# Mixture stage moved into the attention's block, with its first four expert units between the last scores

## The chip, the cores and the metric

The kernel runs on one core of a Trainium2 chip. The metric is the device time of one execution in microseconds (us); lower is better.

Engines are named as in the profile: PE (TensorE, matmuls; PEld are its weight loads), DVE (VectorE), ACT (ScalarE), POOL (GpSimd), and SP (SyncE, which issues all DMAs of this kernel). Each engine works through its own instructions in order and waits for the others at semaphores.

## What is computed

The input x has 4096 tokens of 256 numbers. Four residual layers follow one another, each on the layer-normalised x:

```
x = x + attention(layernorm(x))        # causal softmax, 16 heads of 16
x = x + mixture(layernorm(x))          # 8 experts 256 -> 256, gate keeps the best 2
x = x + nystrom(layernorm(x))          # 64 landmarks, Gaussian kernel, a linear solve
x = x + layernorm(x) @ sign(W).T
```

The mixture computes, for every token, `sum_e gate[e] * (x @ W_e + b_e)`, where the gate is a softmax over the two largest of eight logits. The kernel multiplies all eight experts and weights them afterwards.

## The kernel before

**Tiles.** Tokens are cut into 8 tiles (`NT`) of 512 (`T`), each of four 128-row parts (`SUB`). The heads are cut into four groups of four. There are 32 attention tiles n = 0 to 31 (`ORDER`): group 0 goes through the token tiles upwards, group 1 downwards, group 2 upwards, group 3 downwards. The last eight, n = 24 to 31, are thus token tiles 7, 6, ... 0 of group 3.

**Attention** (`attend`) is one block. `project_order()` and `attend_order()` write one list of steps, and every engine walks the same list and picks what is its own. Steps are: `load` (x from DRAM), `stats`/`apply` (layer norm on DVE), `turn` (transposes), `q`, `v`, `rest` (projections), `store` (parts of q, k, v to DRAM and back as head groups), `m` and `d` (matmuls whose maxima DVE takes, through a ring of four PSUM banks), `t` (the row maxima turned into rows of the query operand), `s` (a score matmul of 512 columns, exponentiated by ACT into `pb`, with three PSUM banks between them) and `a` (a chunk's four heads times v, summed in one bank). After a tile's last `a`, ACT copies the sums to `ob` and SP stores them to DRAM (`attn_sums`). The last 150 or so score steps have no maxima beside them: DVE is through.

**Mixture** (`mix`) starts after a barrier of all engines. A first block loads the softmax denominators of all tiles (`inv_den`), inverts them in one DVE instruction, stores them, and loads the weights. Then ten blocks follow, `step(-1)` to `step(8)`, each closed by a barrier of all engines. A step works on the experts of tile i, the start of tile i+1 and the finish of tile i-1:

- start: SP loads `den_c`, `o_c`, `x_c`; POOL multiplies `o_c` by `den_c` (line 1085); PE projects (`w_out`, line 942); DVE adds the residual and takes the norm's statistics; POOL and ACT finish the norm (`xn_c`, line 131); PE transposes and takes gate logits (line 949); DVE ranks the logits; PE spreads the gates over the biases (lines 956 and 962).
- experts: 16 units, each of two experts for one 128-row part: PE makes 128x512 results (line 979) in one of three banks, DVE adds both to `x_c` (lines 1036 and 1040).
- finish: the next layer norm, its transposes (`xn3t`, line 139) and the landmark rows (line 968).

At the head of a step the engines copy what the step before prepared (`x_next`, `xt_next`, `gate_next`) into the buffers that the experts read (lines 1076, 1093, 1026).

**Nystrom** (`nystrom`) is a block of its own after a barrier; the diff changes nothing in it.

## Time and profile before

| | us |
|---|---|
| time, median of 3 runs | 2548.16 (2547.36 to 2548.8) |
| profiled execution, its own time | 2544.62 |
| span of that execution (first to last instruction) | 2542.9 |
| PE busy / DVE busy / ACT busy / POOL busy | 2349.5 / 1898.4 / 1442.8 / 281.9 |
| mean granted TensorE clock, share of full speed | 0.957 |

The span is shared out by three stages: setup and attention to 1729, the mixture to 2162, Nystrom to the end at 2543. Busy shares are means over stages with different limits, so the rows below are read stage by stage. A number in square brackets at the end of a timeline row is the engine's idle time before it and what ended it.

### The profile page before, as it was taken

To read this page: it belongs to the slowest core of one execution; us is meant where nothing else is said; L and a number is where in the kernel's file an instruction comes from. 1 tells how busy PE (TensorE), PEld (TensorE's weight loads), DVE (VectorE), ACT (ScalarE), POOL (GpSimd) and SP (SyncE) were. 2 spreads that over 40 slices of the span, in tenths; PEclk is the share of its full clock that TensorE was granted. 3 is DMA by queue.
4 is the path that set the end of the run, shared out by engine and by line. 5 is a ranking of instruction groups with operands and counts; after the bars stand their busy time and mean duration, and the time that the engine had idled before them with its cause. 6 is when DMAs were issued, how large, how long until landed. Compare 5 with 4: busy or idle time off the path is not lost. (4 is left out here: it accounts for less than half of the span.)

```text
span 2542.9 us, 37820 instructions
## 1 busy us (share of the span) xinstructions
PE 2349.5 (92%) x13660; PEld 1025.6 (40%) x13660; DVE 1898.4 (75%) x4142; ACT 1442.8 (57%) x2852; POOL 281.9 (11%) x406
## 2 busy tenths in 40 slices
PE   5779999999999999999999999983899888899898
PEld 3442333333333433333333333322444444566455
DVE  4678898888888889998888988601455555788675
ACT  2333777777777776777777777771111111576553
POOL 3221000000000001000000000001011110000453
PEclk8887999999999999999999999996899999999999
DMA  4562210001101103110000000002110100000001
GB/s 143 175 191 77 58 40 27 10 11 32 32 7 33 37 22 94 33 32 11 2 10 12 6 5 5 6 9 79 35 40 25 49 25 1 1 2 1 1 26 42
DMA packets 93678, 91.89 MB, mean 36 GB/s; under 512 B 10416, under 2 KB 80960, under 8 KB 93504
## 3 DMA queue, kind: packets, MB, share of 16 engines
q1 hardware_dynamic: 93504, 89.62, 11.6%
q8 instruction: 103, 1.69, 0.3%
q14 instruction: 71, 0.58, 0.1%
HBM read 55.37 MB, written 33.82 MB: 35 GB/s over the span
## 5 line engine op out<-in xcount | busy, mean ns | idle before, releaser
L807 DVE TENSOR_REDUCE mx<-ps 128x1 f32<-128x512 f32 (+3 forms) x2176 | 1234.4, 635 | 148.5 <-PE ps L667 145.9
L764 ACT ACTIVATE pb<-ps 128x512 f32<-128x512 f32 (+3 forms) x2304 | 1086.7, 587 | 433.5 <-PE ps L704 431.3
L704 PE MATMUL ps<-qb,kb 98*128 98x512 bf16 (+3 forms) x2304 | 797.8, 364 | 12.1 <-ACT pb L764 5.0
L667 PE MATMUL ps<-kb,qb 96*128 96x512 bf16 (+3 forms) x2176 | 753.0, 367 | 28.6 <-DVE mx L807 27.9
L719 PE MATMUL ps<-pb,vb 128*32 128x512 f32 (+2 forms) x4608 | 515.7, 565 | 0.8 <-POOL pb L849 0.8
L704 PEld LDWEIGHTS ps<-qb,kb 98*128 98x128 bf16 x2304 | 218.5, 97 | 391.0 <-ACT pb L764 226.7
L667 PEld LDWEIGHTS ps<-kb,qb 96*128 96x128 bf16 x2176 | 207.5, 98 | 353.3 <-DVE mx L807 202.3
L979 PE MATMUL ps<-w_e,xt_c 128*128 128x512 f32 x512 | 242.8, 623 | 21.9 <-ACT xt_c L1093 21.9
L849 POOL TENSOR_SCALAR_AFFINE_SELECT pb<-pb 128x512 f32<-128x512 f32 x128 | 81.2, 634 | 1452.9 <-ACT pb L764 1452.9
L719 PEld LDWEIGHTS ps<-pb,vb 128*32 128x32 f32 x4608 | 120.5, 109 | 236.2 <-issue 138.1
L979 PEld LDWEIGHTS ps<-w_e,xt_c 128*128 128x128 f32 x512 | 98.1, 199 | 139.5 <-issue 108.4
L1036 DVE SCALAR_TENSOR_TENSOR x_c<-ps,gate,x_c 128x256 f32<-128x256 f32 x120 | 57.7, 481 | 114.2 <-PE ps L979 113.7
L1452 DVE SCALAR_TENSOR_TENSOR w_inv<-col_inv,sc_inv,w_inv 128x64 f32<-128x64 f32 x512 | 106.1, 280 | 2.3
L810 DVE TENSOR_REDUCE mx<-ps 128x4 f32<-128x512 f32 x128 | 88.1, 688 | 11.5 <-PE ps L680 10.0
L633 PE MATMUL ps<-xt_a,w_qkv 128*128 128x512 f32 x128 | 70.1, 678 | 9.9 <-DVE rest L794 9.1
L909 DVE RECIPROCAL inv_den<-inv_den 128x512 f32<-128x512 f32 x1 | 3.4, 3353 | 98.8 <-DMA inv_den<-attn_sums 98.8
L131 ACT ACTIVATE xn_c<-x_next,off_c,rstd_c 128x256 f32<-128x256 f32 x32 | 16.6, 589 | 92.6 <-POOL off_c L124 92.6
L1254 PE MATMUL ps<-la,area 97*128 97x256 f32 x256 | 65.9, 403 | 1.3 <-ACT area L1581 1.3
L942 PE MATMUL ps<-w_out,o_c 128*128 128x256 f32 x128 | 37.3, 456 | 27.7 <-POOL o_c L1085 27.7
L131 ACT ACTIVATE fn_c<-x,foff_c,frstd_c 128x256 f32 (+1 forms) x32 | 16.6, 589 | 74.4 <-POOL foff_c L124 74.4
L1466 DVE RECIPROCAL area<-area 128x512 f32<-128x512 f32 x16 | 53.7, 3353 | 0.6
L1254 PEld LDWEIGHTS ps<-la,area 97*128 97x128 f32 x256 | 48.4, 199 | 7.2 <-ACT area L1581 1.5
(257 smaller groups left out, 1857.8 us busy)
## 6 DMA issues: line engine op xcount, KB each, us to landing
qb<-q_parts SPq DMA_DIRECT2D x192, 64.0 KB, 2.6
kb<-k_parts SPq DMA_DIRECT2D x192, 64.0 KB, 2.8
v_ones<-v_a SPq DMA_DIRECT2D x8, 1024.0 KB, 5.6
vb<-v_ones SPq DMA_DIRECT2D x32, 256.0 KB, 3.4
attn_sums<-ob SPq DMA_DIRECT2D x32, 256.0 KB, 2.2
q_parts<-part SPq DMA_DIRECT2D x24, 256.0 KB, 4.5
k_parts<-part SPq DMA_DIRECT2D x24, 256.0 KB, 2.7
x_a<-in_L_attn_x SPq DMA_DIRECT2D x8, 512.0 KB, 4.5
```

The costliest lines, as they stand in the source:

```text
L633: mm = pe.matmul(ps[:, o % 2, :], w[:, a, ic, c * P:(c + 1) * P], xt[:, i % 2, ic, :], start=(ic == 0), stop=(ic == DC - 1))
L667: pe.matmul(ps[:, bank, 0:wide], qb[0:KROWS, n % QSLOTS, j, s * P:(s + 1) * P], kb[g % 2][0:KROWS, j, b * T:b * T + wide], start=True, sto ...
L704: pe.matmul(ps[:, u % SSLOTS, o:T], kb[g % 2][0:SROWS, j, c * P:(c + 1) * P], qb[0:SROWS, n % QSLOTS, j, o:T], start=True, stop=True).then ...
L719: mm = pe.matmul(ps[32 * j:32 * j + 32, AV, o:T], vb[g % 2][:, c, 32 * j:32 * j + 32], pb[:, q % PSLOTS, j, o:T], start=(c == 0), stop=(q ...
L764: act.activation(pb[:, q % PSLOTS, j, o:T], ps[:, u % SSLOTS, o:T], ACT.Exp).then_inc(sem["probs"], 1)
L807: dve.tensor_reduce(mx[:, n % 2, j, s, at:at + 1], ps[:, bank, 0:wide], AX, ALU.max).then_inc(sem["max_used"], 1)
L810: dve.tensor_reduce(mx[:, n % 2, :, s, 0], ps[:, bank, :].rearrange("p (j n) -> p j n", j=G), AX, ALU.max).then_inc(sem["max_used"], 1)
L849: pool.affine_select(out=part, in_=part, pattern=[[0, G], [1, P]], compare_op=ALU.is_ge, fill=0.0, base=0, channel_multiplier=-1).then_inc ...
L979: mm = pe.matmul(ps[:, EP + n % EBANKS, :], xt[:, c, s * P:(s + 1) * P], we[:, c, e:e + 2, :].rearrange("p e n -> p (e n)"), start=(c == 0 ...
L1036: ch.link(dve.scalar_tensor_tensor(out=x1[:, s, :], in0=bank[:, 0:D], scalar=gate[:, s, e:e + 1], in1=(x1n if n == 0 else x1)[:, s, :], op ...
L1254: mm = pe.matmul(ps[:, slot(("D", i, s)) + g // 2, (g % 2) * D:(g % 2 + 1) * D], ak[i % 2][0:LROWS, g, s * P:(s + 1) * P], laf[0:LROWS, g] ...
L1452: ins = dve.scalar_tensor_tensor(out=w[:, j, :], in0=col[:], scalar=sc[:, j:j + 1], in1=w[:, j, :], op0=ALU.mult, op1=ALU.add)
```

## The change

The mixture's blocks are gone. A class `Mix` holds the same operations as steps of the attention's list; `with_mix` puts those of token tile 7 (the first that group 3 ends) and the preparations of the next tile between steps of the attention, and appends the rest, `mix_order()`. There are no barriers between tiles, no copies at a tile's head (`x1`, `xt` and `gate` have two buffers each), and the tiles go 7, 6, ... 0. The denominators are fetched, inverted and stored by tile (a DVE reciprocal of 16x512 each) and no longer once for all. POOL's selects at the diagonal stand in the common list too. In the projection the loads of x stand up to two tiles earlier.

```diff
-    order = [("load", 0), ("load", 1), ("stats", 0), ("apply", 0), ("turn", 0, 0), ("turn", 0, 1), ("stats", 1), ("apply", 1)]
+    order = [("load", 0), ("load", 1), ("stats", 0), ("apply", 0), ("load", 2), ("turn", 0, 0), ("turn", 0, 1), ("stats", 1), ("apply", 1), ("load", 3)]
...
     for i in range(NT):
-        if i + 2 < NT:
-            order.append(("load", i + 2))
...
             order.append(("apply", i + 2))
+            if i + 4 < NT:
+                order.append(("load", i + 4))
...
+def mix_order():
+    order = []
+    for p in range(NT + 1):
+        more = p + 1 < NT
+        if more:
+            order.append(("mix", "in", p + 1))
+        for n in range(UNITS):
+            if p < NT:
+                order.append(("mix", "e", p, n))
+            if p and n == FINISH_NORM:
+                order.append(("mix", "fnorm", p - 1))
+            if p and n == FINISH_HOT:
+                order.append(("mix", "hot", p - 1))
+            if p and n == FINISH_TURN:
+                order.append(("mix", "fturn", p - 1))
+            if p + 2 < NT and n == FINISH_HOT:
+                order.append(("mix", "den", p + 2))
...
+                if more and n == at:
+                    order.append(("mix", kind, p + 1))
...
+def with_mix(order):
+    last = {n: order.index(("a", n, SUB * (t + 1) - 1)) for n, t in enumerate(ORDER)}
+    first = len(ORDER) - NT
+    ends = max(i for i, st in enumerate(order) if st[0] in ("m", "t", DIAGONAL))
+    put = {last[first - 1]: [("mix", "weights")], last[first + 1]: [("mix", "den", 0)], last[first + 3]: [("mix", "in", 0)],
+           last[first + 4]: [("mix", "den", 1)]}
+    scores = [i for i, st in enumerate(order) if st[0] == "s" and i > ends]
+    early = [("mix", "in", 1)] + [("mix", "e", 0, n) for n in range(E // 2)]
+    for item, at in zip(start_items(0) + early, (2, 8, 28, 36, 40, 44, 56, 64, 74, 80, 96, 112, 128)):
+        put.setdefault(scores[at], []).append(item)
...
+        elif kind == "in":
+            i = MIX_ORDER[p]
+            sp.wait_ge(sem["inv"], p + 1)
+            sp.dma_start(scr.r[i], self.inv[:]).then_inc(sem["r_out"], 16)
+            sp.wait_ge(sem["r_out"], 16 * (p + 1))
+            if p:
+                sp.wait_ge(sem["o_ps"], SUB * p)
+                sp.wait_ge(sem["m_var"], SUB * p)
...
+            for c in range(DC):
+                sp.dma_start(self.den[:, c], bc(rv[i, c], 1, [H // DC, DH, T])).then_inc(sem["den_in"], 16)
+                sp.dma_start(self.o[:, c], ov[i, 0, c]).then_inc(sem["o_in"], 16)
...
+        if kind == "den":
+            if p == 0:
+                dve.memset(self.hot[:], 0.0).then_inc(self.wsem["zero"], 1)
+            dve.wait_ge(sem["d_in"], 16 * (p + 1))
+            dve.reciprocal(self.inv[:], self.inv[:]).then_inc(sem["inv"], 1)
...
-            nc.all_engine_barrier(sems_to_clear=cleared(sem))
-
-        step(-1, start=True, experts=False, finish=False)
-        step(0, start=True, experts=True, finish=False)
-        with nc.Fori(1, NT - 1) as i:
-            step(i, start=True, experts=True, finish=True)
-        step(NT - 1, start=False, experts=True, finish=True)
-        step(NT, start=False, experts=False, finish=True)
```

`start_items(0)` are `out`, `add`, `turn`, `logits`, `ranks`, `pick`, `rows` and `bias` of the first tile, so `out` stands after the third score that has no maxima beside it. Three places where instructions move follow.

SP's queue in the projection, before, from the reload of the first tile's values (`vb`) on. `x_a` is the load of x, `q_parts` and `k_parts` are stores:

```order
L539 DMA vb<-v_ones 128x4x128
L561 DMA x_a<-in_L_attn_x 128x4x256
L554 DMA q_parts<-part 128x2x512 x3
L554 DMA k_parts<-part 128x2x512 x3
L582 DMA v_ones<-v_a 128x4x512
L521 DMA qb<-q_parts 16x4x512 x6
```

The same queue of the change, from the first tile's start on:

```order
L852 DMA x_a<-in_L_attn_x 128x4x256 x3
L845 DMA q_parts<-part 128x2x512 x3
L817 DMA kb<-onesb 2x8x512 x4
L852 DMA x_a<-in_L_attn_x 128x4x256
L845 DMA k_parts<-part 128x2x512 x3
L875 DMA v_ones<-v_a 128x4x512
L812 DMA qb<-q_parts 16x4x512 x6
L824 DMA kb<-k_parts 16x4x512 x6
L830 DMA vb<-v_ones 128x4x128
L845 DMA q_parts<-part 128x2x512 x3
```

The load that stood behind a tile's stores and reloads now stands ahead of them, and loads 2 and 3 are out before the first tile is stored.

DVE's instructions around tile 25 of the attention, before; each `TENSOR_REDUCE` takes the maximum of one ring bank:

```order
L807 TENSOR_REDUCE mx<-ps 128x1 x20
L810 TENSOR_REDUCE mx<-ps 128x4
L807 TENSOR_REDUCE mx<-ps 128x1 x20
L810 TENSOR_REDUCE mx<-ps 128x4
L807 TENSOR_REDUCE mx<-ps 128x1 x20
```

And in the change:

```order
L1109 TENSOR_REDUCE mx<-ps 128x1 x18
L647 MEMSET hot 128x256
L649 RECIPROCAL inv_den<-inv_den 16x512
L1109 TENSOR_REDUCE mx<-ps 128x1 x2
L1112 TENSOR_REDUCE mx<-ps 128x4
```

The first tile's denominators, which DVE must wait for and invert, stand in the middle of the maxima of n = 27.

PE's instructions where the maxima end (line 687 is the last turned row, 704 scores, 719 the products with v), before:

```order
L687 MATMUL ps<-identb,cb 8x128 x4
L704 MATMUL ps<-qb,kb 128x512 x7
L719 MATMUL ps<-pb,vb 32x512 x8
L704 MATMUL ps<-qb,kb 128x512 x8
L719 MATMUL ps<-pb,vb 32x512 x8
```

And in the change:

```order
L983 MATMUL ps<-identb,cb 8x128 x4
L1000 MATMUL ps<-qb,kb 128x512 x3
L592 MATMUL ps<-w_out,o_c 128x256 x8
L1000 MATMUL ps<-qb,kb 128x512 x4
L1015 MATMUL ps<-pb,vb 32x512 x8
L1000 MATMUL ps<-qb,kb 128x512 x8
L1015 MATMUL ps<-pb,vb 32x512 x8
```

The first tile's output projection stands between two scores, so that both wait for it on this engine.

## Rows read from the trace of the kernel before

**Rows 1.** Stages: us, busy of PE, PEld, DVE, ACT, POOL, clock, DMA share, GB/s

```profile
53.80:160.00 106.20, 70.93 (x282) 38.83 (x282) 63.75 (x151) 28.56 (x50) 24.86 (x27) 0.83 0.60 179
160.00:176.70 16.70, 16.46 (x64) 9.14 (x63) 15.17 (x28) 6.86 (x13) 5.54 (x5) 0.93 0.59 172
176.70:191.50 14.80, 14.80 (x60) 8.00 (x59) 14.08 (x26) 5.87 (x11) 4.62 (x4) 1.00 0.81 251
...
224.00:1639.60 1415.60, 1414.23 (x9166) 526.98 (x9164) 1260.43 (x2257) 1035.02 (x2184) 71.07 (x112) 1.00 0.08 24
1639.60:1728.90 89.30, 77.06 (x451) 20.75 (x450) 0.03 (x1) 66.23 (x153) 10.15 (x16) 0.96 0.03 10
1728.90:1791.20 62.30, 18.04 (x54) 12.63 (x54) 11.49 (x30) 3.98 (x9) 4.20 (x7) 0.56 0.24 76
1791.20:2119.00 327.80, 293.90 (x908) 153.59 (x908) 178.70 (x488) 55.63 (x108) 45.53 (x74) 0.94 0.11 34
```

**Rows 2.** Projection: DVE's wait in total (us, times, longest), and two rows of PE

```profile
DVE st_a L99 <- DMA x_a<-in_L_attn_x: 41.6, 6, 13.0
...
51.91 1.89 PE L643 MATMUL ps<-w_qkv,xt_a 128*128 128x256 f32 x8
62.92 3.75 PE L633 MATMUL ps<-xt_a,w_qkv 128*128 128x512 f32 x4 [9.12 <-DVE rest L794]
```

**Rows 3.** SP in the projection: one issue; and issues by line, us to landing last

```profile
55.49 0.44 SPq L561 DMA_DIRECT2D x_a<-in_L_attn_x  x1
...
kb<-k_parts SPq DMA_DIRECT2D x192, 64.0 KB, 2.8
```

**Rows 4.** End of attention tile 25, and the denominators' load and reciprocal

```profile
1582.25 0.38 PE L667 MATMUL ps<-kb,qb 96*128 96x512 bf16 x1
1582.59 0.40 SPq L543 DMA_DIRECT2D attn_sums<-ob  x1
...
inv_den<-attn_sums SPq DMA_DIRECT2D x8, 32.0 KB, 1.8
...
L909 DVE RECIPROCAL inv_den<-inv_den 128x512 f32<-128x512 f32 x1 | 3.4, 3353 | 98.8 <-DMA inv_den<-attn_sums 98.8
```

**Rows 5.** End of attention tile 27, and the scores without maxima

```profile
1633.69 0.60 ACT L769 ACTIVATE ob<-ps 128x512 f32<-128x512 f32 x1
...
1643.93 4.03 ACT L764 ACTIVATE pb<-ps 128x512 f32<-128x512 f32 x8 [1.19 <-PE ps L704]
```

**Rows 6.** The mixture's first tile, up to its norm

```profile
1749.22 0.73 SPq L932 DMA_DIRECT2D den_c<-weight_sums_inverse  x1
...
1758.70 2.48 POOL L1085 TENSOR_TENSOR o_c<-o_c,den_c 128x512 f32<-128x512 f32 x2 [30.97 <-DMA o_c<-attn_sums]
1761.23 6.38 PE L942 MATMUL ps<-w_out,o_c 128*128 128x256 f32 x16 [17.99 <-POOL o_c L1085]
...
1772.34 2.08 ACT L131 ACTIVATE xn_c<-x_next,off_c,rstd_c 128x256 f32<-128x256 f32 x4 [43.39 <-POOL off_c L124]
```

**Rows 7.** PE from the attention's last matmul through the mixture

```profile
1727.87 0.43 PE L719 MATMUL ps<-pb,vb 128*32 128x128 f32 x8 [0.77 <-POOL pb L849]
...
1803.17 3.62 PE L942 MATMUL ps<-w_out,o_c 128*128 128x256 f32 x16
...
2024.62 8.85 PE L979 MATMUL ps<-w_e,xt_c 128*128 128x512 f32 x20 [2.79 <-ACT xt_c L1093]
2035.72 5.41 PE L942 MATMUL ps<-w_out,o_c 128*128 128x256 f32 x16 [2.25 <-POOL o_c L1085]
...
2071.61 8.85 PE L979 MATMUL ps<-w_e,xt_c 128*128 128x512 f32 x20 [2.79 <-ACT xt_c L1093]
...
2129.56 1.04 PE L139 MATMUL ps<-ident,fn_c 128*128 128x128 f32 x8
...
2132.39 17.43 PE L979 MATMUL ps<-w_e,xt_c 128*128 128x512 f32 x40
...
2158.56 3.67 PE L968 MATMUL ps<-fn_c,hot 128*64 128x256 f32 x8
```

More of the change, by code:

```diff
@@ L454, in attend_order @@
     return order
+FINISH_NORM, FINISH_HOT, FINISH_TURN, START_OUT, START_ADD, START_TURN, START_GATE, START_PICK, START_ROWS, START_BIAS = 0, 1, 5, 4, 5, 8, 10, 11, 13, 14
+MIX_ORDER = [ORDER[n] for n in range(len(ORDER) - NT, len(ORDER))]
+UNITS = SUB * E // 2
+EBANKS = 3
+EP, LP = 4, 7
+MIX_NAMES = ["d_in", "inv", "r_out", "den_in", "o_in", "xc_in", "m_dve", "m_pool", "on", "o_ps", "m_var", "m_rstd", "off", "m_xn",
+             "tn_ps", "tn", "gl_ps", "expo", "expd", "gate", "gt_ps", "gt", "bias_ps", "biased", "e_ps", "e_used", "f_var", "f_rstd",
+             "f_off", "f_xn", "f_ps", "f_out", "hot", "l_ps"]
@@ new lines, in start_items @@
+def start_items(p):
+    return [("mix", x, p) for x in ("out", "add", "turn", "logits", "ranks", "pick", "rows", "bias")]
+def mix_order():
[15 more added lines that the diff above has]
+                order.append(("mix", "den", p + 2))
+            for at, kind in ((START_OUT, "out"), (START_ADD, "add"), (START_TURN, "turn"), (START_TURN + 1, "logits"), (START_GATE, "ranks"),
+                             (START_PICK, "pick"), (START_ROWS, "rows"), (START_ROWS + 1, "bias")):
+                if more and n == at:
+                    order.append(("mix", kind, p + 1))
+    return order
@@ new lines, in with_mix @@
+def with_mix(order):
[8 more added lines that the diff above has]
+        put.setdefault(scores[at], []).append(item)
+    return [x for i, st in enumerate(order) for x in [st] + put.get(i, [])] + [x for x in mix_order() if x not in early]
@@ L460, in attend @@
             ["x_in0", "x_in1", "pool", "var", "rstd", "xn", "xt_ps", "xt", "qk_ps", "v_ps", "p1", "rest", "p2", "p3", "v", "q_out", "k_out", "v_out",
[L461 to L462 removed]
+             "scores", "probs", "cut", "summed", "max_ps", "max_used", "neg_max", "turned", "out_sb", "dve", "ones", "ones_b", "mask"] + MIX_NAMES
+    order = with_mix(project_order() + attend_order())
     ring = [st for st in order if st[0] in ("m", "t", DIAGONAL)]
@@ L568, in _ @@
                     n = st[1]
-                    if st[0] == "load":
+                    if st[0] == "mix":
+                        mixer.sync(sp, st, stored)
+                    elif st[0] == "load":
                         load_x(n)
@@ L1697, with build @@
     pass
-def build(nc, io, out, stages=("attend", "mix", "nystrom")):
+def build(nc, io, out, stages=("attend", "nystrom")):
     scr = Names()
```

515 lines of the change are left out of this document (256 added, 259 removed).

## Prediction, made before the changed kernel ran

> **What bounds the kernel now.** I read the stages first, in the table of busy times [rows 1]. Three bounds are to be seen there. From 224 to 1639.6 PE is busy 1414.23 of 1415.60 us and DVE 1260.43: the attention proper is PE's, with DVE close behind. From 1639.6 to 1728.9 DVE has nothing to do, PE is busy for 77.06 of 89.3 us and ACT for 66.23: a ping-pong of scores and exponentials. From 1728.9 to 1791.2 PE is busy for 18.04 of 62.3 us at a mean clock of 0.56: that is the mixture's start, a chain of single operations with nothing beside it. From 1791.2 to 2119 it is busy for 293.9 of 327.8 us at 0.94, in seven steps. The projection (53.8 to 160) has PE at 70.93 of 106.2 us and DVE at 63.75: neither is full, so something else sets its pace.
>
> The waits name it: DVE waited 41.6 us for `x_a`, six times, 13.0 at the longest [rows 2]. PE ended token tile 1 at 53.8 and began tile 2 at 62.92. In SP's queue the load of x went out at 55.49 [rows 3], when all stores and reloads of the tile before had been issued. So each tile waits for the tile before through SP's order.
>
> **Projection: the loads of x.** After the change loads 2 and 3 stand ahead of the first store, load i+4 ahead of the last stores of tile i, whose data DVE finishes later than it frees the x buffer; SP holds nothing back there. The waits for x go. What is next: tile 6, for which the pace was already nearly free of them, took 16.7 us from its first projection to that of tile 7 (160 to 176.7), with DVE busy 15.17 and PE 16.46, against 106.2 from 53.8 to 160 for four tiles and the first wait. Tile 7, without norm work, took 14.8 at a DMA share of 0.81, so the DMA engines can go at that pace: 0.60 of a tile's (160 - 62.9) / 4 = 24.3 us is 14.6 us of their work. I take 17.0 us a tile, DVE's work with a small rest. Tile 2's first maxima need the reloads of tile 0, issued until 55.4 and landing some 2.8 us later [rows 3], while PE would ask at 53.8 + 1.7 = 55.5: 2.8 us of wait. Tile 7 then starts at 53.8 + 2.8 + 5 x 17.0 = 141.6 and not at 176.7. **Gain 35.1.** Bounds: nothing but the 9.12 us before tile 2 (if the reloads pace it), and 106.2 + 16.7 - 5 x 14.8 = 48.9.
>
> **Attention: the first denominators.** The DVE steps of `den` 0 stand among the maxima. SP stores tile 25's sums at 1582.59 to 1582.99 and can then issue the load (some 0.4), which lands 1.8 later, at 1585.2; the reciprocal takes 3.35 (its rows are as long as in the old one, 512) and ends at 1588.6; the first freed ring bank follows at about 1589.3 [rows 4]. PE finds no free bank from the matmul that ran at 1582.25 on: the ring is four deep. That is a stall of 7 us. PE, full before, has no room to win it back [rows 1]. After a like stall of 9.12 us four projection matmuls took 3.75 us, where four of that size take 17.43 / 10 = 1.74 [rows 2, 7]: 2.0 us for a clock fallen to its lower level. **Cost 9.0**, between 0 (if DVE stood idle there anyway) and 11.
>
> **Attention: the first output projection.** `out` 0 stands after the third score without maxima beside it; PE gets there at about 1639.6. It needs POOL's product, POOL needs the loads, SP issues them once the inverted denominators are in DRAM. SP is free after tile 27's sums are copied (1634.29) and stored (0.4): store of the inverse 0.6, landing 1.8, first load at 1637.1 [rows 4, 5]. From that issue to PE's first projection matmul it took 1749.22 to 1761.23, 12.0 us, and the 16 matmuls took 6.38 at the low clock [rows 6]. So PE waits till 1649.1 and resumes scores at 1655.5, 15.9 us late; ACT has about 1.6 us of scores in hand. **Cost 14.3**, between 2 (the matmuls at 3.62, part hidden) and 16. In this wait stand the scores and `a` steps of tiles 28 on.
>
> The loads alone took 9.5 us (1749.22 to 1758.70). The Trainium skill (DMA: Bandwidth & Descriptors, Anatomy of one DMA) has about 2 us fixed plus the bytes at 436 GB/s; the five loads are 1.5 MB, which would be about 5.6 us, an estimate by that page, and the sum below would be 3.9 us smaller. The row goes before it.
>
> **Attention: the rest put in.** ACT's period for eight scores is 4.03 busy and 1.19 idle while PE is in `a` [rows 5]. Work on ACT between scores adds itself: norm 2.08, transposed copy 1.0, exponential 0.2, gate row copy 0.6, together 3.9. Work on PE hides behind ACT's three scores in hand (1.5 us), less after an `a`: logits 0.9, biases 1.0, four expert units of 1.74 (two after an `a`, 1.0 each, two not, 0.4) 2.8; the gate's transposes and the norm's nothing, as they are shorter than 1.5. **Cost 8.6**, between 4 and 16 (everything added). The second tile's reciprocal falls where DVE is idle. The ten weight loads hold SP for some 5 us when tile 23 ends; only rows that are wanted tens of us later are behind them. POOL's `in` 1 blocks its selects, but 20 us ahead of the next one.
>
> **Mixture.** Before, 1728.3 (last matmul of the attention) to 2162.2 (last landmark row) [rows 7]: 433.9. After:
> - A step now lasts 2071.61 - 2024.62 = 46.99. The wait at its head (2.79) goes, with barrier and copies; the wait for POOL (2.25) goes, since SP's loads for tile p+1 are only held by that tile's predecessors and start half a step earlier; with no idle time the projection takes 3.62 and not 5.41. 46.99 - 2.79 - 2.25 - 1.79 = 40.2. Six of them: 241.2.
> - DVE gets a reciprocal of 3.35 a tile. It was busy 178.7 in seven steps, 25.5 each: 29 of 40.2. At its place (after unit 1, with the norm's statistics before it) it is 6 us behind PE at worst; three banks and the 3.6 us projection after unit 4 cover that. Without this cover it would be up to 3.4 a step.
> - The rest of the first tile: a step without finish (2129.56 to 2132.39 is 2.8) and without four units (7.0): 30.4. `den` 2 stands ahead of it on DVE behind the last store: store and load issues, landing 1.8, reciprocal 3.35, end 6.7 us after the attention; units 4 and 5 to 8.8; the residual and norm up to ACT's first part 1761.23 + 6.38 = 1767.6 to 1772.34, 4.7, plus 0.8: 14.3, and PE is there at 12.1. With its pacing by ACT's parts: 3.7. Together 34.1.
> - The last tile's experts, 16 x 1.74 + 2.8 = 30.7; its finish 2149.8 to 2162.2 less one barrier of 0.9: 11.5.
>
> Sum 34.1 + 241.2 + 30.7 + 11.5 = 317.5. **Gain 116.4.** Bounds: 100 (2.3 of wait a step stay) to 122.
>
> **Sum.** 35.1 + 116.4 - 9.0 - 14.3 - 8.6 = 119.6. From the profiled execution's own 2544.62 (span 2542.9) this gives 2425.0; the median of the runs shown is 3.5 us above that execution: **2429**.
>
> **Rivals.**
> - *The waits put into the attention are mostly hidden* (chance 0.15). For it: the bounds above; loads without rival traffic may be faster than in the old prologue. Against it: SP's chain has only some 5 us before PE's call. About 24 us less: 2405.
> - *Reloads pace the projection* (0.17). SP needs about 12 us a tile and the DMA engines 14.6; maxima are taken soon after tiles are stored, and PE waits at each for `q` and `k` parts. At 20.5 us a tile the gain is 17.5 less: 2446.
> - *A wait per step stays in the mixture* (0.10), by DVE's added reciprocal or by SP's chain: 4 us x 6: 2453.
> - *Slower* (0.02): the clock. At 0.94 from 1791 to 2119 the mixture is near full speed, but its start had 0.56 with gaps between short work. Of the 317.5 us after the attention, whatever runs at the lower level (1.2 GHz, half speed) takes twice as long; the gain of 119.6 is gone when 38% of it does. With half of it, 159 more: 2588. Every row with PE in continuous work shows 0.93 to 1.00, and the change takes idle time out. The Trainium skill (TensorE: Matmul & The Clock Gate, HAM oscillation) has this mechanism for kernels that wait for loads between short bursts of matmuls; the two long waits above are such gaps, but single ones.
> - *The change does not shorten the path* (0.01): 2548. The 62.3 us with PE 29% busy [rows 1] would have to come back elsewhere, and no other engine is at its limit there.
>
> **Numbers.** The likeliest, both waits in the attention and the full gains, has 0.55 and its own range 2417 to 2441. 0.15, 0.17 and 0.10 reach 2402 on one side and 2453 on the other. Range **2402 to 2454**. A measurement of this kernel tells some 0.2% (5 us) from no change. Faster 0.97, same 0.01, slower 0.02.
>
> **What the changed profile would show.** Right: DVE's waits for `x_a` below 5 us and maxima of tile 5 on from 190 and not 224; one DVE gap of 4 us before a 16x512 reciprocal of 3.35, with a PE gap of 7 beside it; a PE gap of 8 to 10 us before the first `w_out` matmul, in front of tile 28's scores; steps of 40 us without a gap at their head; one of 2 to 4 us before the second tile's transposes. Wrong: a projection tile over 19 us; no PE gap before `w_out`; steps over 43 us; a clock below 0.9 after the attention.

## The result, and the profile after

The changed kernel takes 2437.09 us (median of 4 runs, 2433.99 to 2442.08), the kernel before 2548.48 in the runs made beside it (4 runs, 2547.36 to 2553.83): a ratio of 0.9561, 95% interval 0.9539 to 0.9582. The prediction was 2429, range 2402 to 2454. The sum was made for the profiled execution, so it is held against that: 2433.99 us (span 2432.3, clock 0.979), where the forecast said 2425.0. The gain is 110.6 and not 119.6 us.

The stages of the changed kernel: projection from tile 2 to tile 6, attention with maxima, attention without maxima, the mixture's first part. The columns are those of [rows 1]:

```profile
53.80:144.00 90.20, 80.88 (x342) 46.37 (x346) 74.06 (x166) 35.20 (x62) 29.16 (x29) 0.96 0.75 230
190.80:1610.50 1419.70, 1406.58 (x9036) 525.86 (x9130) 1259.32 (x2249) 1032.02 (x2177) 71.07 (x112) 1.00 0.09 26
1615.80:1733.00 117.20, 94.67 (x521) 33.19 (x522) 15.41 (x37) 70.01 (x160) 16.91 (x24) 0.90 0.11 33
1733.00:1780.00 47.00, 43.30 (x136) 23.47 (x135) 32.56 (x73) 6.23 (x12) 5.95 (x10) 0.96 0.16 42
```

The stage that had PE busy for 18.04 of 62.3 us in [rows 1] is gone: behind the attention PE is busy for 43.30 of 47. The stage ahead of it grew from 89.3 to 117.2 us, with PE idle for 22.5 of them. The projection's PE share rose from 0.67 to 0.90.

**Projection.** DVE's wait for x (in total, times, longest), against 41.6 us in [rows 2], and PE's first projection of tile 2 and of tile 7:

```profile
DVE st_a L99 <- DMA x_a<-in_L_attn_x: 1.5, 1, 1.5
...
54.52 1.88 PE L929 MATMUL ps<-xt_a,w_qkv 128*128 128x512 f32 x4
...
144.06 1.88 PE L929 MATMUL ps<-xt_a,w_qkv 128*128 128x512 f32 x4
```

The 9.12 us ahead of tile 2 are gone, and tile 7 starts at 144.06; 141.6 was forecast, and it was 176.7 before. PE stands 3.28 us behind the first of these rows, where the forecast had 2.8 for the reloads. The last turned rows, before and after:

```profile
222.96 0.59 PE L687 MATMUL ps<-identb,cb 128*8 128x128 bf16 x4 [1.66 <-DVE cb L819]
...
190.33 0.59 PE L983 MATMUL ps<-identb,cb 128*8 128x128 bf16 x4 [1.66 <-DVE cb L1121]
```

**The first denominators.** DVE and PE at this place:

```profile
1485.83 0.27 DVE L647 MEMSET hot<- 128x256 f32 x1
1488.94 3.34 DVE L649 RECIPROCAL inv_den<-inv_den 16x512 f32<-16x512 f32 x1 [2.85 <-DMA inv_den<-attn_sums]
...
1492.62 0.61 PE L963 MATMUL ps<-kb,qb 96*128 96x512 bf16 x1 [5.49 <-DVE mx L1109]
...
1497.85 2.43 PE L1015 MATMUL ps<-pb,vb 128*32 128x512 f32 x16
```

DVE waits 2.85 us and inverts for 3.34; PE stands 5.49, and the matmul that had taken 0.38 then takes 0.61 for some 7 us, until the sums with v (2.43 here, 1.92 before) are over. In SP's queue the sums of tiles 25 and 26 are stored 72.50 us apart. Before, these two stores stood at 1518.76 and, in [rows 4], at 1582.59, 63.83 apart: 8.7 us for this place. The store of tile 25 before, then both after:

```profile
1518.76 0.33 SPq L543 DMA_DIRECT2D attn_sums<-ob  x1
...
1486.24 0.33 SPq L834 DMA_DIRECT2D attn_sums<-ob  x1
...
1558.74 0.40 SPq L834 DMA_DIRECT2D attn_sums<-ob  x1
```

**The first output projection.** SP, POOL, PE and ACT, each with the wait in front:

```profile
1612.72 0.68 SPq L575 DMA_DIRECT2D den_c<-weight_sums_inverse  x1
...
1623.36 2.60 POOL L715 TENSOR_TENSOR o_c<-o_c,den_c 128x512 f32<-128x512 f32 x2 [15.17 <-DMA o_c<-attn_sums]
...
1626.11 6.63 PE L592 MATMUL ps<-w_out,o_c 128*128 128x256 f32 x16 [10.35 <-POOL o_c L715]
...
1632.99 2.06 ACT L1062 ACTIVATE pb<-ps 128x512 f32<-128x512 f32 x4 [16.05 <-PE ps L1000]
...
1637.53 2.07 ACT L131 ACTIVATE xn_c<-x_c,off_c,rstd_c 128x256 f32<-128x256 f32 x4 [0.20 <-POOL off_c L124]
...
1645.86 4.03 ACT L1062 ACTIVATE pb<-ps 128x512 f32<-128x512 f32 x8 [3.35 <-PE ps L1000]
```

Before, ACT went from score to score here without a gap of its own ([rows 5] has 1.19 a period, while PE is in `a`). Now it stands 16.05 us. The wait of 3.35 further down is 1.19 and 2.16 more: PE had waited 2.36 us for ACT's norm, and its next `a` took 3.64 instead of 1.92. The loads took 10.6 us from the first issue to POOL's first product; [rows 6] had 9.5.

**Mixture.** PE from the attention's last step through the steps, as in [rows 7]:

```profile
1732.16 0.43 PE L1015 MATMUL ps<-pb,vb 128*32 128x128 f32 x8 [0.77 <-POOL pb L1148]
...
1734.34 3.62 PE L592 MATMUL ps<-w_out,o_c 128*128 128x256 f32 x16
...
1747.26 2.16 PE L139 MATMUL ps<-ident,xn_c 128*128 128x128 f32 x8 [2.43 <-ACT xn_c L131]
...
1762.06 0.60 PE L611 MATMUL ps<-ident,gate 128*8 128x128 f32 x4 [1.16 <-DVE gate L677]
...
1803.15 0.60 PE L611 MATMUL ps<-ident,gate 128*8 128x128 f32 x4 [1.76 <-DVE gate L677]
...
1980.04 3.62 PE L592 MATMUL ps<-w_out,o_c 128*128 128x256 f32 x16
...
2049.56 3.07 PE L638 MATMUL ps<-fn_c,hot 128*64 128x256 f32 x8
```

Six steps lie between the projections at 1734.34 and 1980.04: 40.95 us each. No step has a wait at its head. In front of the gates' transposes PE waits 1.16, 1.76, 1.65, 1.19, 1.35, 0.82 and 0.28 us; in the kernel before, the same waits were at most 0.40 from the second tile on.

The terms, forecast and read from the two profiled executions:

| term | forecast | measured | from |
|---|---|---|---|
| projection | 35.1 | 32.6 | first transposes of the last turned rows, 222.96 and 190.33 |
| first denominators | -9.0 | -8.7 | the two stores |
| first output projection | -14.3 | -16.1 | ACT's wait |
| rest put into the attention | -8.6 | -12.1 | store of tile 27's sums to the last `a`: 93.56 and 121.70, less 16.05 |
| mixture | 116.4 | 113.9 | last `a` to the last landmark row: 434.4 and 320.5 |
| behind the mixture | 0 | 1.0 | |
| sum | 119.6 | 110.6 | |

### The profile page after: what moved, and what is told of

Same layout as the page of the kernel before. It is cut to its first block and busy times, and to the rows that moved or that the text cites. A ratio compares the mean times of both kernels' runs of the same rounds, so it can differ in the third digit from the quotient of the medians.

```text
span 2432.3 us, 37243 instructions
## 1 busy us (share of the span) xinstructions
PE 2312.3 (95%) x13558; PEld 1015.2 (42%) x13660; DVE 1918.6 (79%) x4133; ACT 1433.0 (59%) x2820; POOL 276.1 (11%) x398
## 5 line engine op out<-in xcount | busy, mean ns | idle before, releaser
L627 PE MATMUL ps<-w_e,xt_c 128*128 128x512 f32 x256 | 117.3, 602 | 0.0
L627 PE MATMUL ps<-w_e,xt_d 128*128 128x512 f32 x256 | 114.6, 596 | 0.0
L692 DVE SCALAR_TENSOR_TENSOR x_c<-ps,gate,x_c 128x256 f32<-128x256 f32 x64 | 30.4, 475 | 78.6 <-PE ps L627 78.3
L131 ACT ACTIVATE fn_c<-x,foff_c,frstd_c 128x256 f32<-128x256 f32 x32 | 16.6, 589 | 106.1 <-POOL foff_c L124 106.1
L627 PEld LDWEIGHTS ps<-w_e,xt_d 128*128 128x128 f32 x256 | 47.4, 190 | 54.9 <-issue 50.6
L627 PEld LDWEIGHTS ps<-w_e,xt_c 128*128 128x128 f32 x256 | 47.4, 192 | 51.7 <-issue 48.7
L929 PE MATMUL ps<-xt_a,w_qkv 128*128 128x512 f32 x128 | 64.7, 633 | 0.8 <-ACT xt_a L1051 0.8
L692 DVE SCALAR_TENSOR_TENSOR x_d<-ps,gate,x_d 128x256 f32<-128x256 f32 x64 | 30.4, 475 | 41.1 <-PE ps L627 40.8
L976 PE MATMUL ps<-kb,qb 96*128 96x128 bf16 x512 | 50.7, 222 | 10.1 <-issue 4.0
```

The source lines that it names most:

```text
L627: mm = pe.matmul(ps[:, EP + u % EBANKS, :], self.xt[p % 2][:, c, s * P:(s + 1) * P], self.we[:, c, e:e + 2, :].rearrange("p e n -> p (e n) ...
L929: mm = pe.matmul(ps[:, o % 2, :], w[:, a, ic, c * P:(c + 1) * P], xt[:, i % 2, ic, :], start=(ic == 0), stop=(ic == DC - 1))
```

## The experiments

Each kernel is the changed one with the edit shown; gains are against its 2437.09 us unless another is named, ratios against the kernel before in runs on the same chip. "Tail" is the time from the store of tile 27's sums to the attention's last `a` (93.6 before, 121.7 in the changed kernel). It is read from one execution each time, and the changed kernel's own tail, in runs that leave its steps as they are, came out between 118.6 and 121.9, so that single readings tell little under 3 us.

**The loads of x put back.**

```diff
-    order = [("load", 0), ..., ("apply", 0), ("load", 2), ("turn", 0, 0), ("turn", 0, 1), ..., ("apply", 1), ("load", 3)]
+    order = [("load", 0), ..., ("apply", 0), ("turn", 0, 0), ("turn", 0, 1), ..., ("apply", 1)]
     for i in range(NT):
+        if i + 2 < NT:
+            order.append(("load", i + 2))
...
-            if i + 4 < NT:
-                order.append(("load", i + 4))
```

> The changed kernel with the loads of x put back to where they stood before the change; nothing else differs. The changed kernel's profile shows the projection 32.6 us shorter than before (last turned rows at 190.9 us instead of 223.5). Theory A (the loads' place in SP's queue is the whole of it): this kernel is 32.6 us slower than the changed one, about 2470 us, a ratio of 0.969 to the kernel before; DVE waits some 41 us for x again, and everything after the projection has the changed kernel's times plus 32.6. Rival B (part of the gain comes from elsewhere in the change, or is given back later, as by a lower clock after the projection): the difference is under 27 us or over 38.

2467.23 us, ratio 0.9686 (0.9656 to 0.9717): 30.1 slower. DVE's wait for x is 38.6 us again, and the last turned rows come at 223.15. Theory A holds: the place of these loads in SP's queue is worth over a quarter of the whole gain.

**The reciprocal 18 maxima later.** The DVE half of `den` 0 gets a name of its own, `recip`.

```diff
-    put = {..., last[first + 1]: [("mix", "den", 0)], last[first + 3]: [("mix", "in", 0)],
+    put = {..., last[first + 1]: [("mix", "den", 0)], last[first + 1] + 40: [("mix", "recip", 0)], last[first + 3]: [("mix", "in", 0)],
```

> The changed kernel with only the DVE steps of the first tile's denominators moved 18 maxima later, still among the maxima; their load is issued where it was. In the changed kernel DVE waited 2.85 us for the load and was busy 3.34 with the reciprocal, PE stood 5.5 us, ran 1.6 times slower for some 7 us after it, and was 8.7 us late in all. Theory A (the wait for the load and the reciprocal add up, and the lower clock comes with the length of PE's idle time): the PE gap is 2.6 us, the clock stays at its upper level, and the kernel gains 6 us, 2431. Rival B (the reciprocal is what costs, the wait is hidden by the ring): the gap stays over 4.5 us and the gain is under 2. Rival C (the gap shrinks, but the clock falls all the same): gain 3.

2430.59 us, 0.9532 (0.9509 to 0.9555). DVE and PE there:

```profile
1497.19 3.28 DVE L649 RECIPROCAL inv_den<-inv_den 16x512 f32<-16x512 f32 x1
...
1501.17 0.39 PE L976 MATMUL ps<-kb,qb 96*128 96x128 bf16 x4 [3.36 <-DVE mx L1109]
...
1502.21 0.63 PE L963 MATMUL ps<-kb,qb 96*128 96x512 bf16 x1
```

The load is not waited for, and PE stands 3.36 us, not the 2.6 of theory A; the matmul that follows takes 0.63 again, for 3.4 us instead of 7. The two stores are 68.80 apart: 5.0 us of cost where it was 8.7, a gain of 3.7. By the trace that is nearest to theory C, with part of A: wait and reciprocal add up, but even the shorter gap brings the lower clock. The medians differ by 6.5, which is theory A's number, but its conditions (a gap of 2.6, the upper clock throughout) are not met, and with intervals of some 6 us to either side the medians can't tell 3 from 6. The profiled execution is the slowest of the five, 2440.8 us: one of its mixture steps takes 46.6 us (1855.40 to 1902.02), with a wait of 2.31 for the gates and some 10 us at the lower clock behind it (biases 3.77 for 1.99, units 3.78 for 1.98).

**The output projection later.**

```diff
-    for item, at in zip(start_items(0) + early, (2, 8, 28, 36, 40, 44, 56, 64, 74, 80, 96, 112, 128)):
+    for item, at in zip(start_items(0) + early, (22, 26, 44, 52, 56, 60, 70, 78, 86, 92, 104, 116, 128)):
```

> The changed kernel with the first tile's output projection after the 23rd score of the attention's tail instead of the third, and the rest of the first tile's steps spread behind it; SP's and POOL's orders are nearly as they were. In the changed kernel ACT had no score for 16.05 us at this place (PE's gap before the projection 10.35, its matmuls 6.63 at the lower clock), and another 2.2 us went in a later step at the lower clock. Theory A (the wait is one of place alone: the product is ready at 1626 us, and PE comes to it at 1630): no gap, the matmuls take 3.6, of which ACT's scores in hand hide 1.5; 2.1 are left of 18.2, gain 16, about 2421. Rival B (the loads themselves or the lower clock make PE late wherever it stands): gain under 8. Rival C (the steps packed closer behind it wait for each other): gain 8 to 13, with PE or ACT gaps at logits, rows or biases.

2425.46 us, 0.9516 (0.9488 to 0.9544): gain 11.6, tail 111.4. The wait in front of the projection is gone, so it was one of place. But ACT behind it, with its waits:

```profile
1633.27 2.06 ACT L1062 ACTIVATE pb<-ps 128x512 f32<-128x512 f32 x4 [4.64 <-PE ps L1000]
1635.85 2.07 ACT L131 ACTIVATE xn_c<-x_c,off_c,rstd_c 128x256 f32<-128x256 f32 x4 [0.51 <-POOL off_c L124]
...
1642.56 3.04 ACT L1062 ACTIVATE pb<-ps 128x512 f32<-128x512 f32 x6 [2.72 <-PE ps L1000]
```

The projection takes 3.62 us of PE at full clock, and ACT's gap is 4.64 where a period has 1.19: 3.45 of it are not hidden, against 2.1 in theory A, since it stands right ahead of an `a`. The norm adds its 2.07, half a microsecond of wait, and 1.5 in the next gap, where PE had stood for ACT and works at the lower clock. Together 7.6 of the 18.2 us stay here: theory C's size, by another cause.

**Both waits taken away.**

```diff
-    put = {..., last[first + 1]: [("mix", "den", 0)], last[first + 3]: [("mix", "in", 0)],
+    put = {..., last[first + 1]: [("mix", "den", 0)],
-    for item, at in zip(start_items(0) + early, (2, 8, 28, ...)):
+    for item, at in zip([("mix", "recip", 0), ("mix", "in", 0)] + start_items(0) + early,
+                        (0, 1, 34, 38, 54, 60, 64, 68, 74, 80, 86, 92, 104, 116, 128)):
```

> The changed kernel with both waits inside the attention taken away: the first reciprocal stands after the first score of the tail, where DVE has no maxima left, its load is issued where it was, the inverse and the projection's loads after the second score, and the output projection after the 35th, with the rest of the first tile's steps packed behind it. Theory A (both costs, 8.7 and 18.2 less 2.1, are costs of place and add up): gain 24.8, about 2412, ratio to the kernel before 0.9465. Rival B (the chain store, load, product moves with the reciprocal, so PE waits at its new place): a gap before the projection, gain 9 to 18. Rival C (closer packing gives back part): gaps at logits, rows or biases, gain 15 to 22.

2417.50 us, 0.9487 (0.9464 to 0.9511): gain 19.6, in the span of theory C. The two stores are 63.81 apart, as before the change: the denominators cost nothing where DVE is idle. The tail is 113.2 us; ACT stands 2.47 us for POOL ahead of its norm, and 3.45 and 2.67 at the logits and the biases, the gaps that theory C had named.

**No expert units inside the attention.**

```diff
-    early = [("mix", "in", 1)] + [("mix", "e", 0, n) for n in range(E // 2)]
+    early = [("mix", "in", 1)]
```

> The changed kernel without the four expert units inside the attention: they stand behind it, where the mixture's order has them; all other steps of the first tile stay inside. In the changed kernel the four units lengthened the attention by 3.6 us (the stores of the sums of tiles 28 to 31 against the kernel before), and behind the attention four units take 7.0. Theory A (PE's work in the tail costs half of itself, and behind it the full time): slower than the changed kernel by 3.4, about 2440.5, of which a median tells little and the profile's landmarks most: the attention ends 3.6 earlier, the mixture lasts 7.0 longer. Rival B (the units give the mixture's first steps cover, so that more is lost): 8 or more slower, with a longer wait before the second tile's transposes. Rival C (without them the second tile's product, norm and transposes are ready late): PE gap over 5 us there.

2439.69 us, 0.9564 (0.9551 to 0.9577), which timing alone does not tell from the changed kernel. The landmarks do: from the store of tile 28's sums to the last `a` it is 55.4 us with none of the units, 59.1 in the run that follows, which has them: 3.7 for four units. Behind the attention the four take 7.0. So the expert units that the change is named for are worth some 3 us of the 110, as read from one execution each; that is theory A. The same stretch was 53.3 before the change, so the biases in it cost 2.1.

**The gates' transposes one unit later.**

```diff
-... START_PICK, START_ROWS, START_BIAS = ..., 11, 13, 14
+... START_PICK, START_ROWS, START_BIAS = ..., 11, 14, 15
```

> The changed kernel with the transposes of the gates and the biases one expert unit later in each step of the mixture. In the changed kernel PE waited for the gates in front of these transposes 1.16, 1.76, 1.65, 1.19, 1.35, 0.82 and 0.28 us, 8.2 in all, and the steps took 41.0 us and not the 40.2 forecast. Theory A (the gates come one wait too late and nothing else is behind it): the seven waits go and steps take 39.9: gain 8, about 2429. Rival B (the wait moves to the next tile's first units or to the biases): gain under 3.

2427.22 us, 0.9517 (0.9504 to 0.9530): gain 9.9. The seven waits are gone, and the six steps between the projections take 39.8 us each ((1969.09 - 1730.17) / 6), 6.8 less in all. Theory A.

**Nothing inside the attention.**

```diff
-    put = {last[first - 1]: [("mix", "weights")], last[first + 1]: [("mix", "den", 0)], ...}
...
-    return [...] + [x for x in mix_order() if x not in early]
+    put = {last[first - 1]: [("mix", "weights")]}
+    start = [("mix", "den", 0), ("mix", "in", 0), ("mix", "den", 1)] + start_items(0)
+    return [...] + start + mix_order()
```

> The changed kernel with nothing of the mixture but its weight loads inside the attention: the first tile's denominators, loads, output projection, norm, gate and biases and all its expert units stand behind the attention's last step. The pipelined steps without barriers and the moved loads of x stay. Theory A (by the traces of before and after): the attention gets 8.7 + 28.1 us shorter, the first tile's chain alone takes the 62 us that it took before, less some 2 for the barrier, and four units more are 7: slower than the changed kernel by 30, about 2467. So of the mixture's gain about 77 us would be net of overlap only in part: some 48 from the pipelined steps, 30 from the overlap. Rival B (the loads are quicker without the old copies and reloads beside them): slower by under 20. Rival C (the lower clock after the idle chain costs more): slower by over 40.

2460.55 us, 0.9643 (0.9630 to 0.9656): 23.5 slower than the changed kernel, between theory A's 30 and rival B. PE behind the attention:

```profile
1716.10 5.33 PE L589 MATMUL ps<-w_out,o_c 128*128 128x256 f32 x16 [21.55 <-POOL o_c L712]
1726.88 2.17 PE L139 MATMUL ps<-ident,xn_c 128*128 128x128 f32 x8 [5.45 <-ACT xn_c L131]
...
1747.42 11.89 PE L624 MATMUL ps<-w_e,xt_c 128*128 128x512 f32 x20 [1.51 <-DVE x_c L678]
```

The first chain takes 52.9 us from the end of the last `a` (1694.5) to the first unit; it took 63.4 before (1728.3 to 1791.65), and theory A had let it keep all but 2 of that. So the change's three parts are, as far as parts add up, which no run tests for all three at once: the loads of x, 30.1; the mixture in pipelined steps without barriers and copies, 2548.48 - 2460.55 - 30.1 = 57.8; and the overlap with the attention, 23.5, as it was placed.

**Both, and the transposes later.** The edits of the fourth and the sixth run together.

> The changed kernel with the first tile's denominators and output projection placed as in the run with both waits taken away (2417.5 us, 0.9487 of the kernel before), and the gates' transposes one unit later in each step of the mixture. Theory A (the two edits touch different stages and add up): 8 below that run, about 2410, ratio 0.946. Rival B (the waits for the gates are given back elsewhere in the step): no better than 2415.

2412.01 us, 0.9450 (0.9437 to 0.9463): 5.5 better than the fourth run by the medians, where theory A had 8 and the waits for the gates were 6.3 us in all. Together the edits gain 25.1, and singly 19.6 and 9.9; within the intervals they add up. Its tail is 110.8 us, though the steps in it are those of the fourth run with 113.2; ACT waits 2.48 us there for POOL ahead of its norm.

**PE's work in pieces.** On top of the run before it. The tail's items by number of the score that they stand behind; `out`, `logits`, `bias` and the units take a part's number and do only that part of their matmuls.

```diff
+    tail = [(0, "recip"), (1, "in"), (34, "out", 0), (36, "out", 1), (42, "out", 2), (45, "out", 3), (54, "add"), (61, "turn"),
+            (67, "logits", 0), (69, "logits", 1), (70, "ranks"), (72, "pick"), (77, "rows"), (82, "bias", 0), (84, "bias", 1)]
+    units = [(90, 0, 0), (92, 0, 1), (104, 1, 0), (108, 1, 1), (115, 2, 0), (117, 2, 1), (122, 3, 0), (124, 3, 1)]
```

> The version with both waits taken away and the gates' transposes one unit later (2412.0 us), with PE's work of the first tile cut into pieces of at most 1.0 us, each placed behind the fifth or a later score of a group of eight: the output projection in four, the logits and the biases in two, each of the four expert units in two; ACT's norm stands eight scores later, since ACT stood 2.48 us in front of it there. In that version the stretch from the store of tile 27's sums to the attention's last step lasts 110.8 us against 93.6 in the kernel before, 17.2 more, of which ACT's own added work is 3.9. Theory A (a piece of PE's work is free if it lies where PE waits for ACT, 1.55 us in each 5.2, and costs only what exceeds that): the stretch lasts 93.6 + 3.9 + 3 = 100.5, gain 10, about 2402, ratio 0.941. Rival B (whatever is put into PE's stream delays ACT by about half of itself, cut or not): gain 2 to 4. Rival C (only the norm's place counts): gain 2.5.

2405.07 us, 0.9439 (0.9426 to 0.9452): 6.9 better than that run by the medians and 2.8 by the ratios; the tail is 107.2 us, 3.6 shorter, and not 100.5. Theory A fails: pieces are not free where PE waits for ACT. Rivals B and C both fit. POOL and ACT at the norm:

```profile
1636.12 0.64 POOL L1161 TENSOR_SCALAR_AFFINE_SELECT pb<-pb 128x512 f32<-128x512 f32 x1 [1.66 <-ACT pb L1075]
1636.85 0.23 POOL L108 TENSOR_SCALAR rstd_c<-mv_c 128x4 f32<-128x4 f32 x1
...
1638.84 2.07 ACT L131 ACTIVATE xn_c<-x_c,off_c,rstd_c 128x256 f32<-128x256 f32 x4 [1.87 <-POOL off_c L124]
```

DVE had the statistics at 1635.3, but POOL's norm work stood behind its selects, and ACT reached its norm 1.87 us too early. One place in the program's common order was the wrong one for two engines.

**POOL's product behind the gates.** Edit of the changed kernel:

```diff
         if kind == "in":
+            if p > 1:
+                pool.wait_ge(sem["gate"], p)
             pool.wait_ge(sem["den_in"], 32 * (p + 1))
```

> The changed kernel with one wait more, on POOL alone: from the third tile on its product of sums and inverse denominators waits until DVE has finished the gates of the tile before. In the changed kernel DVE's comparison of 128x256 took 1.33 us where POOL's product ran beside it and 0.42 where it did not, and PE waited 0.8 to 1.8 us for the gates in six steps and 0.28 in the last, which has no product. Theory A (DVE and POOL get in each other's way, and this is most of the wait for the gates): the comparisons take 0.42 throughout, the waits for the gates fall to about 0.3 from the second step on, gain 5 to 6, about 2431.5. Rival B (the wait for the gates is DVE's order, units before ranks, whatever POOL does): the comparison gets shorter but the wait stays over 0.8, gain under 2. Rival C (the product comes late, and PE waits for it before the output projection): slower.

2427.75 us, 0.9527 (0.9514 to 0.9540): gain 9.3. First the changed kernel in one step, with POOL's two products beside DVE's comparisons:

```profile
1878.21 2.61 POOL L715 TENSOR_TENSOR o_c<-o_c,den_c 128x512 f32<-128x512 f32 x2 [7.74 <-DMA o_c<-attn_sums]
...
1879.77 1.33 DVE L663 TENSOR_TENSOR more<-lg 128x256 f32<-128x256 f32 x1
1881.02 0.41 DVE L664 TENSOR_TENSOR ties<-lg 128x256 f32<-128x256 f32 x1
```

Then DVE and PE in this run, whose seven waits are all 0.28:

```profile
1873.72 0.42 DVE L663 TENSOR_TENSOR more<-lg 128x256 f32<-128x256 f32 x1
...
1877.67 0.60 PE L611 MATMUL ps<-ident,gate 128*8 128x128 f32 x4 [0.28 <-DVE gate L677]
```

A wait added to POOL made the kernel faster. All eight of these comparisons now take 0.42. The six steps take 239.3 us (1732.13 to 1971.47) where the changed kernel took 245.7: 6.4 less, and the seven waits are 6.2 shorter in sum. Theory A by the trace; the median gain of 9.3 is over its 5 to 6, by less than the intervals.

**The later reciprocals at the end of a step.**

```diff
-            if p + 2 < NT and n == FINISH_HOT:
+            if p + 2 < NT and n == START_ROWS + 2:
                 order.append(("mix", "den", p + 2))
```

> The changed kernel with the reciprocal of a later tile's denominators moved from the second expert unit of each step of the mixture to its end. Theory A (the forecast's: three banks and the output projection cover the reciprocal's 3.3 us, and the waits for the gates have another cause): steps of 41 us as in the changed kernel, no difference over 2 us. Rival B (the reciprocal makes DVE late for the gates): the waits for the gates go, steps of 40, 6 us faster. Rival C (at its new place, in front of the next tile's units or norm, it delays PE): slower by 6 or more.

2501.61 us, 0.9819 (0.9803 to 0.9836): 64.5 slower. Rival C had the sign and a lower bound (6), but not the cause. The seven waits for the gates are 0.28 here too, as rival B had it; but POOL's product has moved behind the gates as well (1833.19, transposes at 1811.60), and the tenth run removes the waits with the reciprocal left in its place. DVE, POOL and PE in one step:

```profile
1818.72 3.33 DVE L649 RECIPROCAL inv_den<-inv_den 16x512 f32<-16x512 f32 x1
...
1833.19 2.60 POOL L715 TENSOR_TENSOR o_c<-o_c,den_c 128x512 f32<-128x512 f32 x2 [34.83 <-DMA o_c<-attn_sums]
...
1835.94 5.56 PE L592 MATMUL ps<-w_out,o_c 128*128 128x256 f32 x16 [8.29 <-POOL o_c L715]
```

The reciprocal is the first link of the next tile's loads: store, loads, product and projection come 13.9 us behind its end, and PE asks for it 5.6 us after that end. PE stands some 8 us in each of six steps and then works at the lower clock (5.56 us for 3.62). What I had weighed was DVE's time; what counts at this place is the chain behind it.

**The norm's parts apart.** On top of the version in pieces, `norm` is ACT's half of `add`; the units begin behind score 104; POOL's later products wait for the gates.

```diff
-    ... (45, "out", 3), (54, "add"), (61, "turn"), (67, "logits", 0), (69, "logits", 1), ...
+    ... (45, "out", 3), (50, "add"), (59, "norm"), (67, "turn"), (74, "logits", 0), (76, "logits", 1), ...
```

> The version with PE's work in pieces (2405.1 us, 0.9439 of the kernel before), with the first norm's parts placed engine by engine: POOL's four small operations four scores earlier, between its selects of the short scores, and ACT's four norm operations five scores later, the transposes, logits, gates, biases and expert units after them moved on accordingly; and with POOL's later products waiting for the gates, as in the run that did so alone. In the version with pieces the stretch from the store of tile 27's sums to the attention's last step lasted 107.2 us against 93.6 before; ACT stood 1.87 us for POOL, which had four selects in front of its norm work, PE stood 3.41 us at the next score and then ran at the lower clock, its next sums at 3.39 instead of 1.92. Theory A (the rest of the tail's excess hangs on this one place): the two waits and the lower clock go, the stretch lasts 102 to 103.5, gain 4 to 5, about 2400.5, ratio 0.942. Rival B (pieces of PE's work cost about half of themselves wherever they lie, and the norm's place little): gain under 2.

2398.59 us (2394.53 to 2401.40), 0.9404 (0.9380 to 0.9428), the fastest of all: 38.5 better than the changed kernel and 6.5 better than the version in pieces. ACT there:

```profile
1640.30 1.57 ACT L1077 ACTIVATE pb<-ps 128x512 f32<-128x512 f32 x3
1641.73 2.08 ACT L131 ACTIVATE xn_c<-x_c,off_c,rstd_c 128x256 f32<-128x256 f32 x4
1643.69 1.58 ACT L1077 ACTIVATE pb<-ps 128x512 f32<-128x512 f32 x3
```

The norm has no idle time on either side, and the tail is 102.5 us, 4.7 shorter. Theory A. What the projection costs when it is cut shows in ACT's rows around its first two parts:

```profile
1624.81 3.25 ACT L1077 ACTIVATE pb<-ps 128x512 f32<-128x512 f32 x6 [1.19 <-PE ps L1015]
1628.27 1.09 ACT L1077 ACTIVATE pb<-ps 128x512 f32<-128x512 f32 x2 [0.21 <-PE ps L1015]
1630.66 1.85 ACT L1077 ACTIVATE pb<-ps 128x512 f32<-128x512 f32 x4 [1.31 <-PE ps L1015]
```

This period lasts 5.85 us, against 5.21 in [rows 5]: 0.64 for two parts of 0.87, where the whole of 3.62 cost 3.45. What is left over the 93.6 is 8.9, of which 3.9 is ACT's own work. Two sums with v run at the lower clock, behind the biases and in the last tile; but the kernel before has two such sums in its tail as well. The first two rows are from before, the other two from this run:

```profile
1668.51 2.96 PE L719 MATMUL ps<-pb,vb 128*32 128x512 f32 x16
...
1698.00 2.88 PE L719 MATMUL ps<-pb,vb 128*32 128x512 f32 x16
...
1667.93 3.12 PE L1030 MATMUL ps<-pb,vb 128*32 128x512 f32 x16
...
1697.64 2.79 PE L1030 MATMUL ps<-pb,vb 128*32 128x512 f32 x16
```

A step of this form takes 1.71 at the full clock, so they cost 2.5 us here and 2.4 before and explain nothing of the 8.9. The other 5.0 us are not assigned; the cut pieces of PE's work are the likeliest place, by the 0.64 above.

## Why the prediction was right, and where it missed

The mechanism was right: three places in which PE stood still go, and two new waits in the attention take a part of it back. The sum was 9.0 us too high, and of the signs named beforehand one was on the wrong side: a projection tile of over 19 us, which tile 2 is with 20.8. The forecast's own 2.8 of wait and 17.0 of pace make 19.8, so that sign did not fit it. Step by step:

**Projection: the loads of x, 32.6 for 35.1.** Right in its cause, as the first run shows. A pace of 17.0 us a tile was forecast from tile 6 alone; tile 7 came 2.5 us late because tile 2, with its wait and the lower clock behind it (20.8, where 19.8 was forecast), and the tiles 3 and 4 (18.2 and 17.6) are slower than that, 5 and 6 faster (16.3, 16.5). The rival that reloads pace it at 20.5 did not come.

**First denominators, 8.7 for 9.0.** Right in size, with two errors that cancel. The stall is 5.49 and not 7 us (DVE waits 2.85 for the load, not 4), and the lower clock costs 3.2 and not 2.0: it lasts for some 7 us here, and the 2.0 was read from four matmuls of 3.75 in all. And the place was misread: the store at 1582.59 in [rows 4] is that of tile 26; tile 25's is the one at 1518.76, so the stall came a tile earlier than the prediction said. DVE is about as busy before that store (56.99 of 64.0 us) as behind it (43.85 of 51.0), so the price should be much the same; no run has the stall in the other place.

**First output projection, 16.1 for 14.3.** The wait was 10.35 for 9.5, the matmuls 6.63 for 6.38, and ACT had less in hand than 1.6. The third run shows that the wait hangs on the place alone. The prediction also weighed a fit, some 2 us and the bytes at 436 GB/s, measured for one DMA that GpSimd issues (the Trainium skill, DMA: Bandwidth & Descriptors, Anatomy of one DMA); for the five loads here, which SP issues, it gives an estimate of 5.6 us. That would have made the cost 3.9 smaller, and so the gain larger; "the sum" in that sentence can only mean the cost. The loads took 10.6 here and 10.6 in the run with nothing inside the attention (1702.80 to 1713.35). The row of before was the better guide, and still 1.1 short.

**Rest put into the attention, 12.1 for 8.6: the term that missed most.** By ACT's rows the norm costs its 2.1 and the slow `a` behind it 2.2, which the forecast did not have; logits cost 1.9 for 0.9 and the biases 2.6 for 1.0 (2.1 in the fifth run); the units 3.7 for 2.8 (the fifth run); the copies and the exponential together nothing, where 1.8 were forecast, in part because a sum with v beside them took 2.96 us before (1668.51, the lower clock) and takes 1.71 now. The premise that PE's work up to 1.5 us hides behind ACT's three scores in hand is too kind: those scores are also what bridges the next `a`. A whole operation of 2 to 3.6 us costs nearly all of itself (the third run), one cut into parts of 0.9 a third (the last). Some 3 us of this vary from one execution to the next: the same tail took 118.8, 118.8 and 118.6 us in the first, sixth and tenth runs, and 121.9 and 121.6 in the second and eleventh. In the longer ones PE is longer at the lower clock (the 16 matmuls 5.7 to 6.63 and not 5.3, or the sums with v behind the biases 3.64 and not 2.4).

**Mixture, 113.9 for 116.4.** Steps of 40.95 for 40.2. The waits that were to go are gone. The step that missed is that nothing new would be waited for: there are waits for the gates, 8.2 us in seven. The rival had looked for such a wait at DVE's reciprocal or in SP's chain; it was DVE and POOL in each other's way, as the tenth run shows. Without it the steps are 39.9, a little better than forecast. The second tile's transposes wait 2.43 us, inside the 2 to 4 given. The cover of the reciprocal was judged rightly, but not what hangs on it (the eleventh run).

**The slower rival** did not come: 0.99 of the clock is granted over the mixture's steps. But the longer gaps inside continuous work had their echo at half speed: 5.49 us of idle time and then 0.61 for 0.38; 10.35 and then 6.63 for 3.62; 2.43 and then 2.16 for 1.04, while behind 1.76 us the transposes and the matmuls after them took their usual 0.60 and 1.88. The echo can come late: behind the 2.31 us in the second run the transposes took 0.60, and the next 10 us went at half speed. And it is not tied to a long gap alone: the kernel before has the sums of 2.96 and 2.88 with no gap of PE over 0.4 us in the 10 us ahead. The rule for kernels that wait between short bursts (the Trainium skill, TensorE: Matmul & The Clock Gate, HAM oscillation) agrees with the rows behind the long gaps in kind. That the continuous work between the gaps kept it from spreading is a reading, not shown by a run.

Open are some 5 us of the fastest version's tail, and what brings the lower clock to its last tile, where PE had no gap over 0.6 us, as to two places of the kernel before. The gains in medians for the waits for the gates (9.9 and 9.3) are larger than what the traces show in the steps (6.8 and 6.4). Intervals of some 5 us allow that; a wait that is sometimes long enough for the lower clock, as in the second run's profiled step of 46.6 us, would also give it, and no run tells the two apart.

## What to carry to other kernels

When one engine's in-order stream gets another stage's work, ask for each piece what it waits for at that place and what the engines behind it wait for: moving two items to where their inputs are ready, with no work removed, was worth 19.6 us here. A shared order for all engines puts an item at the same place for each of them; give each engine's part its own place. And a cheap operation that heads a chain of loads is placed by the chain's length, not by its own time.

## What the hardware showed that was not expected

DVE's comparison of two 128x256 operands in SBUF takes 0.42 us alone and up to 1.33 in the changed kernel (1.46 in the sixth run) while POOL multiplies two 128x512 operands (1.30 each); it ends about when POOL's instruction does (1879.77 + 1.33 = 1881.10, POOL 1880.82). That fits the rule that the two engines share a port pair, held for a whole instruction, and that a DVE operation with two inputs in SBUF contends for it with a POOL operation that reads SBUF (the Trainium skill, SBUF — State Buffer, SBUF: two separate sides); with POOL's product elsewhere all of the comparisons took 0.42.

A reciprocal on 16 partitions of 512 takes 3.34 us, as much as the one on 128 partitions in [rows 4] (3.35), while one of 128x4 takes 0.18 us (line 676): the length of a row sets the time, and not the number of partitions.
